# Four-layer graph network on one core: another order of the LSTM's first steps, of the convolution pieces between them, and identity products in the last turn

## The edit

The first two steps are taken stream by stream: both of stream 0, and then both of stream 1. The four convolution pieces have other places and streams: a key of `FILL` is now the stream and step before which a piece is put, the value its stream and batch. In the last turn the same four places hold ten products of the identity with itself (128x128), written to a forget bank.

```diff
@@ -1337,7 +1337,8 @@
     AGG_0, ROWS, AGG_1, FEATURES = 0, 2, 4, 6
     HI_FIRST = 3
     NORMALISE_AT, SPLIT_AT = (5, 6), 8
-    FILL = {(0, 2): 0, (0, 4): 1, (1, 4): 0, (1, 7): 1}
+    FILL = {(1, 2): (1, 0), (0, 4): (0, 0), (1, 4): (1, 1), (0, 7): (0, 1)}
+    WARM = 10
     CLASSES = 12
     SLOTS = -(-N // CLASSES)
     HALF = CLASSES * SLOTS // 2
@@ -1540,7 +1541,9 @@
             return unit[0] == 2 and unit[1] == 1
 
         UN = len(UNITS)
-        ORDER = [(s, n) for n in range(UN) for s in streams]
+        FIRST_PASS = 2
+        ORDER = [(s, n) for s in streams for n in range(FIRST_PASS)] + [(s, n) for n in range(FIRST_PASS, UN) for s in streams]
+        drained_before = {(of, n + 1): b for (_, n), (of, b) in FILL.items()}
         later = [n for n, unit in enumerate(UNITS) if unit[1] > 0]
 
         def bank_of(s, f):
...
@@ -1628,7 +1631,8 @@
                         if n == 3:
                             copy_evens(s, u, lo_of)
                         if ahead and (s.number, n) in FILL:
-                            agg(s, u + 1, AGG_0, 0, (FILL[s.number, n],))
+                            of, b = FILL[s.number, n]
+                            agg(streams[of], u + 1, AGG_0, 0, (b,))
                         if further and n in NORMALISE_AT:
                             normalise(s, u + 2, NORMALISE_AT.index(n))
                         if further and n == SPLIT_AT:
@@ -1723,8 +1727,8 @@
                         users = [k for k in range(n) if g in gates_of(UNITS[k][1])]
                         if users and (p == 1 or t > 0 or g == OUTPUT):
                             pe.wait_ge(s.gates_read, READS * u + before[users[-1]] + gates_of(UNITS[users[-1]][1]).index(g) + 1)
-                        if ahead and g == FORGET and (s.number, n - 1) in FILL:
-                            pe.wait_ge(s.drained, 4 * (u + 1) + FILL[s.number, n - 1] + 1)
+                        if ahead and g == FORGET and (s.number, n) in drained_before:
+                            pe.wait_ge(s.drained, 4 * (u + 1) + drained_before[s.number, n] + 1)
                         if p == 1:
                             split_matmul(pe, out_x(g), w_x(g), x, True, True).then_inc(s.gates_full, 1)
                         elif t > 0:
@@ -1742,12 +1746,17 @@
                             last = pe.transpose(s.banks[b][:, k * P:(k + 1) * P], s.h_full[:, c:c + P], ident[:, :])
                         last.then_inc(s.out_filled, 1)
 
-                def fill(s, u, n):
-
+                def fill(at, u, n, ahead):
+
+                    of, b = FILL[at.number, n]
+                    s = streams[of]
                     users = [k for k in range(n) if FORGET in gates_of(UNITS[k][1])]
                     if users:
                         pe.wait_ge(s.gates_read, READS * u + before[users[-1]] + gates_of(UNITS[users[-1]][1]).index(FORGET) + 1)
-                    conv_input(s, u + 1, FILL[s.number, n])
+                    if ahead:
+                        conv_input(s, u + 1, b)
+                    else:
+                        keep_warm(pe, bank_of(s, AGG_0), ident, WARM)
 
                 def turn(u, ahead):
                     s0, s1 = streams
@@ -1757,8 +1766,8 @@
                     conv_h1(s1, u, (1,))
                     by_features(s1, u)
                     for s, n in ORDER:
-                        if ahead and (s.number, n) in FILL:
-                            fill(s, u, n)
+                        if (s.number, n) in FILL:
+                            fill(s, u, n, ahead)
                         lstm_step(s, u, n, ahead)
                     for s in streams:
                         pe.wait_ge(s.gates_read, READS * (u + 1))
```

## What the kernel has to compute

```python
h = relu(einsum('ts,bsh->bth', adj, x @ Wg0 + bg0))
h = relu(einsum('ts,bsh->bth', adj, h @ Wg1 + bg1))
for p in range(1, 5):
    nw = T // p
    wins = h[:, :nw * p, :].reshape(B * nw, p, H)
    # per step: g = x_t @ Wih.T + h @ Whh.T + bias;  i, f, gg, o = split(g)
    #           c = sigmoid(f) * c + sigmoid(i) * tanh(gg);  h = sigmoid(o) * tanh(c)
    last = lstm_last(Wih[p-1], Whh[p-1], bih[p-1], bhh[p-1], wins)
    h = h.at[:, arange(nw) * p + p - 1, :].set(last.reshape(B, nw, H))
x = x + h
```

## Baseline

| What | us or share |
|---|---|
| Median of three runs | 1171.6 (1171.39 to 1174.71) |
| The profiled execution's own time | 1170.99 |
| Its span in the trace | 1169.2 |
| TensorE busy | 1056.3 (90%) |
| VectorE busy | 847.3 (72%) |
| ScalarE busy | 590.9 (51%) |
| Mean granted TensorE clock | 0.975 |

### One profiled run, no edit

One profiled execution on the slowest core, in us unless ns is written; L12 is line 12 of the kernel. 1 busy time (PEld: TensorE's weight loads), 2 busy tenths in 40 slices (PEclk: granted clock), 3 DMA queues, 4 the chain that ended last, 5 costly groups with the idle time before them and its releaser, 6 DMA issues. The chain is left out here.

```text
span 1169.2 us, 16762 instructions
## 1 busy us (share of the span) xinstructions
PE 1056.3 (90%) x5437; PEld 874.1 (75%) x5437; DVE 847.3 (72%) x2104; ACT 590.9 (51%) x1160; POOL 82.8 (7%) x90
## 2 busy tenths in 40 slices
PE   5899999999999999995899777989998999999986
PEld 5777878787877777784688346869886887798786
DVE  6735777676767777578896668667787785776777
ACT  2323445353535352434354772387747755763764
POOL 0002020202020110102000001100010000000000
PEclk9999999999999999998899898999999999999998
DMA  7000000000000000000000030000010001001001
GB/s 189 10 1 1 1 0 0 0 0 0 0 0 0 0 0 0 0 1 0 1 1 0 1 72 1 1 1 1 1 37 1 1 1 36 1 1 37 0 1 36
DMA packets 27556, 12.74 MB, mean 11 GB/s; under 512 B 7152, under 2 KB 26480, under 8 KB 27504
## 3 DMA queue, kind: packets, MB, share of 16 engines
q1 hardware_dynamic: 27504, 12.09, 4.1%
HBM read 7.89 MB, written 4.19 MB: 10 GB/s over the span
## 5 line engine op out<-in xcount | busy, mean ns | idle before, releaser
L868 DVE TENSOR_TENSOR Y<-bank_a,Y 128x512 f32<-128x512 f32 x48 | 33.1, 689 | 87.8 <-PE bank_a L44 87.8
L1598 ACT ACTIVATE Y<-s_c 128x512 f32<-128x512 f32 (+2 forms) x88 | 45.5, 517 | 80.5 <-DVE s_c L1821 51.9
L741 ACT ACTIVATE Y<-Y,neg_max 128x512 f32<-128x512 f32 x64 | 46.1, 721 | 78.5 <-DVE neg_max L909 76.4
L1592 ACT ACTIVATE Y<-bank_a,gate_bias 128x512 f32<-128x512 f32 (+2 forms) x156 | 76.3, 564 | 10.4 <-PE bank_a L1705 9.7
L1592 ACT ACTIVATE Y<-bank_b,gate_bias 128x512 f32<-128x512 f32 (+2 forms) x156 | 75.6, 562 | 8.3 <-PE bank_b L1705 8.1
L165 POOL TENSOR_TENSOR ln_rstd<-ln_var,pow_half 128x8 f32<-128x8 f32 (+1 forms) x24 | 39.4, 1640 | 504.2 <-DVE ln_var L159 504.2
L173 ACT ACTIVATE Y<-X,ln_shift,ln_rstd 128x128 f32 (+1 forms) x128 | 51.0, 482 | 34.9 <-POOL ln_shift L167 34.9
L1839 DVE TENSOR_TENSOR s_h_hi<-Y 128x512 fp32r<-128x512 f32 (+2 forms) x64 | 35.2, 550 | 37.3 <-ACT Y L1598 37.3
L572 PE MATMUL bank_b<-ident,Y 128*128 128x128 f32 x320 | 46.0, 280 | 14.4 <-ACT Y L741 7.2
L572 PE MATMUL bank_a<-ident,Y 128*128 128x128 f32 x384 | 53.6, 275 | 5.8 <-ACT Y L173 2.5
L42 PE MATMUL bank_a<-x_t_hi,R_hi 128*128 128x512 f32 x144 | 57.1, 397 | 0.0
(11 more groups left out here) (408 smaller groups left out, 3244.4 us busy)
## 6 DMA issues: line engine op xcount, KB each, us to landing
X<-in_x_dram SPq DMA_DIRECT2D x16, 256.0 KB, 4.4
out_dram<-X SPq DMA_DIRECT2D x16, 256.0 KB, 2.6
adj_rows<-in_adj_dram SPq DMA_DIRECT2D x1, 1024.0 KB, 6.0
lstm_raw<-in_L_gnn_Whh_dram SPq DMA_DIRECT2D x1, 768.0 KB, 7.9
w_raw<-in_L_gnn_W_dram SPq DMA_DIRECT2D x2, 128.0 KB, 2.2
wg_raw<-in_L_gnn_Wg_dram SPq DMA_DIRECT2D x2, 64.0 KB, 5.2
bg_raw<-in_L_gnn_bg_dram SPq DMA_DIRECT2D x2, 64.0 KB, 3.9
w_raw<-in_L_gnn_w_dram SPq DMA_DIRECT2D x1, 64.0 KB, 5.2
```

Of the source, the lines that this page charges most:

```text
L741: act.activation(probs[:, nt, :], scores[:, nt, :], ACT.Exp, bias=neg_max[:, b, nt:nt + 1], scale=-1.0, accum_out=row_sum[:, b, nt:nt + 1] ...
L1592: act.activation(dst, src, ACT.Tanh if g == CELL else ACT.Sigmoid, bias=gate_bias[:, p - 1, g:g + 1]).then_inc(s.gates_read, 1)
L1598: act.activation(dst, src, ACT.Tanh).then_inc(s.has_tc, 1)
```

## Measured

The edit hardly moved the run time (+0.42%).

The changed kernel takes 1177.99 us (median of six runs, 1176.84 to 1180.75); the kernel before took 1172.99 us in the runs beside it. The ratio is 1.0042, with a 95% interval of 1.0027 to 1.0057: slower, by 5 us. The profiled execution of the changed kernel took 1180.75 us, with a span of 1179.0 us and a mean granted clock of 0.968 (before: 1170.99, 1169.2 and 0.975).

What follows compares the result with a forecast made beforehand. The prediction took the two recurrences, waiting for VectorE and ScalarE in turns, to set the pace in the first pass. Its terms, 5.8 - 2.5 + 3 - 1 = 5.3 us slower, gave 1176.9 us, range 1170 to 1183.

Steps and rivals of the forecast that it cites:

- The lost overlap: First pass of each turn: ScalarE waits for the same stream's hidden value, 1.4 us in each of four turns, 5.8 us lost.
- The removed wait of 1.7 us: TensorE's wait for the drained convolution, three times, 5.0 us in all, goes; counted by half, 2.5 us returned.
- The last piece: Last convolution piece, moved to the first stream: less time to drain it, may cost 1 us in each of three turns, 3 us.
- The identity products: Last turn: they fill an idle stretch of TensorE behind which the clock was 0.76 for 5 us; may return 1 us.
- The other side: TensorE sets the turn: 1.4 us vanish, 5.0 us and some 2 us of clock return, 1165 us; chance of faster 0.14.

## Afterwards

### Why the prediction was right

1177 us was forecast, slower with a chance of 0.68, and 1178 us measured. The main cause of the loss is the one that was named first: in the stream-by-stream order ScalarE cannot read a step's gates until VectorE has made the same stream's last hidden value, and VectorE's cell products in the first pass are 4.15 us apart in place of 3.45, twice in each turn. With this wait moved ahead of the output gate alone, and nothing else changed, the kernel took 1170.84 us, 7.1 us less than the changed one; in its trace 5.4 us of that lie in the first pass, where the products are 3.45 us apart again, and most of the rest is a clock fall that came later. The second cause is the last convolution piece on stream 0: taken out before step 7 instead of behind it, it gave 4.3 us back. With both edits the kernel took 1168.22 us, 4.6 us under the kernel before in the runs beside it, and the two parts of the turns that had grown were back at their old lengths: no loss is left that a third cause would have to explain. The new place of the first piece returns 3.7 us in the trace.

- The lost overlap, 5.8 us in four turns: right in mechanism and size. The trace shows 1.4 us in each turn (15.2 us to stream 0's step 2, before 13.8), 5.6 us. The forecast did not see what follows in TensorE: with the new order alone, the last turn lost 3.6 us, not 1.4, and the trace shows TensorE idle for 3.30 us ahead of stream 1's step 2, with a granted clock of 0.66 in the 5 us behind. The kernel before had a like wait and clock (2.92 us, 0.66) ahead of stream 0's step 2, at no such cost; that the place makes the difference was not tried.
- The removed wait of 1.7 us, three times, counted by half at 2.5 us: mis-sized. Each of the first three turns got 1.2 to 1.3 us back at that place, 3.7 us. And it is no gain of the pieces by themselves: with the new pieces in the old order, this part of the turns was 3.5 us longer, since the piece then stood in stream 1's way.
- The last piece, 1 us in each of three turns for the shorter time to drain it, 3 us: right in mechanism, too small. TensorE waits 2.25, 2.26 and 1.93 us for it at stream 0's step 8, where the kernel before waited 1.1, 1.1 and 0.4 us for its last piece at stream 1's step 8, and the turns are 4.7 us longer behind stream 0's step 3. The forecast had no clock in this term; in the second turn the granted clock was 0.50 for 3 us behind the wait, and that turn lost 2.2 us where the first lost 1.0 and the third 1.5. The Trainium skill, in "TensorE: Matmul & The Clock Gate", Part 1, says that "the default state is throttled, and activity releases the throttle"; the trace agrees, with 0.50 behind the 2.26 us wait of the second turn, but the equal wait of the first turn (2.25 us) shows that the length of the idle time alone does not decide.
- The identity products, 1 us returned: in the sum the last turn is 1.2 us longer than before, where 1.4 lost and 1 returned made 0.4. Their worth in the new order is much larger: without them the kernel took 1181.54 us, 3.6 us more, with the clock at 0.50 for 5 us in the last turn. They mostly make up for what the new order itself costs behind the first pass of that turn (2.2 us with the order alone).
- The other side, on which TensorE sets the turn and swallows the delay: it did not happen. With the new order alone no part of the 1.4 us was taken up in any turn.

The terms as measured in the trace of the layer are 5.6 - 3.7 + 4.7, and -0.2 for the rest of the last turn: 6.4 us, against 5.3 forecast and 5.0 between the medians. Two terms were off by 1.2 and 1.7 us in opposite directions, so the sum was better than its parts: the mechanism was foreseen, but that the total came within 0.3 us of the medians is partly luck.

### What to carry to other kernels

When two streams share in-order engines, their alternation can also hide a stream's wait for its own last step; before putting two steps of one stream back to back, look for waits that are wider than the hazard (here the whole gate buffer was held for the hidden value, while only the output gate was still being read). A piece of filler work is paid for not only where it is put but where its buffer is next needed: check how many steps lie between, and drain it as early as the engines that drain it have nothing better to do. Judge filler and order together, since a place that gained 3.7 us in one order cost 3.5 us in the other.

### What the runs showed of the hardware

- Waits of TensorE of nearly the same length were followed by a lower clock in one turn and not in another: 2.26 us in the second turn of the changed kernel (0.50 for 3 us behind it), 2.25 us in the first (1.00 throughout); the second turn lost 1.2 us more than the first. Nor had TensorE to be partly idle before: in the second turn's first pass it was busy throughout the 10 us up to 883 us, then waited 2.12 us, and the clock was 0.66 in the 5 us behind; in the last turn the same wait was followed by 1.00.
- The same instructions with the same waits took 77.9 us in one kernel's last turn and 79.8 in another's, with the clock at 0.66 in one and 0.50 in the other in the 5 us behind a wait of 3.30 us, and at 1.00 and 0.66 behind one of 1.95 us.
- Ten identity products, 2.39 us of TensorE at the full clock, put into an idle stretch of some 3 us, were followed by a granted clock of 1.00 to the last step of the turn; four such groups made this turn 2.4 and 4.3 us shorter than the same turn without them in two other kernels.
